# Output projection of the wide self-attention: 24 fp16 part products replaced by 8 fp32 matmuls

**Trace summary.** The page is one execution under the profiler, slowest core; times in us unless marked ns, Lnnn a source line. Parts: engine busy times, 40 slices in busy tenths (PEclk is TensorE's granted clock), DMA queues, the critical chain, the costliest instruction groups (busy, mean ns, idle before and its releaser), DMA issues. The chain is left out here.

```text
span 1136.8 us, 45007 instructions; the slowest of 8 cores (1132.2 to 1136.8 us)
## 1 busy us (share of the span) xinstructions
PE 962.7 (85%) x17873; PEld 742.3 (65%) x17873; DVE 901.2 (79%) x2122; ACT 793.6 (70%) x1894; POOL 746.2 (66%) x899
## 2 busy tenths in 40 slices
PE   3899998799999999976899989898897664898795
PEld 3677777677777777755666666666674221686684
DVE  2677889988887787754899999999995798764694
ACT  2566776666666666642888888888885985686673
POOL 1677776667777777643988888888875530894341
PEclk9899999999999999995899999999998998799798
DMA  5610000000000000000000000000000000000000
GB/s 149 156 20 3 3 3 3 3 3 3 3 3 3 3 3 3 3 1 14 24 22 24 21 23 24 21 23 20 23 15 2 1 0 1 2 2 2 2 5 20
DMA packets 38834, 18.73 MB, mean 16 GB/s; under 512 B 16291, under 2 KB 38118, under 8 KB 38630
## 3 DMA queue, kind: packets, MB, share of 16 engines
q1 hardware_dynamic: 38196, 15.79, 5.6%
q10 hardware_dynamic: 434, 0.07, 0.0%
HBM read 15.32 MB, written 0.52 MB: 14 GB/s over the span
## 5 line engine op out<-in xcount | busy, mean ns | idle before, releaser
L875 POOL TENSOR_TENSOR sa_sc<-sa_sc,sa_mx 128x1024 f32<-128x1024 f32 x64 | 123.8, 1934 | 83.6 <-DVE sa_mx L779 83.6
L720 ACT ACTIVATE sa_sc<-sa_sc 128x1024 f32<-128x1024 f32 x64 | 67.6, 1057 | 129.8 <-POOL sa_sc L875 129.8
L881 POOL TENSOR_TENSOR sa_sc<-sa_sc,sa_rs 128x1024 f32<-128x1024 f32 x64 | 121.8, 1903 | 47.8 <-DVE sa_rs L790 47.8
L1496 POOL TENSOR_TENSOR ca_sc<-ca_sc,ca_mx 128x1024 f32<-128x1024 f32 x64 | 121.7, 1902 | 7.8 <-DVE ca_mx L1428 7.7
L672 PE MATMUL sa_misc<-w_a_wo,sa_oT 128*128 128x128 f16 x1536 | 98.1, 221 | 17.4 <-DVE sa_oT L796 17.4
L619 PE MATMUL sa_qq<-sa_xT,w_a_wq 128*128 128x128 f16 x1536 | 110.5, 223 | 0.0
L672 PEld LDWEIGHTS sa_misc<-w_a_wo,sa_oT 128*128 128x128 f16 x1536 | 87.1, 98 | 31.2 <-DVE sa_oT L796 30.3
L619 PEld LDWEIGHTS sa_qq<-sa_xT,w_a_wq 128*128 128x128 f16 x1536 | 96.3, 102 | 3.7
L796 DVE SCALAR_TENSOR_TENSOR sa_oT<-sa_oo,sa_oT 128x512 f16<-128x512 f32 x128 | 82.0, 682 | 7.8 <-ACT sa_oT L734 7.8
L1507 POOL TENSOR_TENSOR ca_kz<-ca_kT,w_constant 128x512 f32<-128x512 f32 x64 | 66.8, 1043 | 31.7 <-ACT ca_kT L1358 31.5
L1423 DVE TENSOR_TENSOR ca_sc<-ca_ss,ca_mask 128x512 f32<-128x512 f32 x128 | 81.9, 682 | 6.7 <-PE ca_ss L1295 6.4
(11 more groups left out here) (311 smaller groups left out, 2721.4 us busy)
## 6 DMA issues: line engine op xcount, KB each, us to landing
ca_contextT<-in_ctx_dram SPq DMA_DIRECT2D x64, 64.0 KB, 2.0
w_x<-in_x_dram SPq DMA_DIRECT2D x7, 512.0 KB, 9.0
ca_mask<-in_mask_BxSxS_ff_dram SPq DMA_DIRECT2D x64, 32.0 KB, 1.8
w_h<-in_L_attn_Wq_dram SPq DMA_DIRECT2D x1, 512.0 KB
w_h<-in_L_attn_Wout_dram SPq DMA_DIRECT2D x1, 512.0 KB
raw_x_wq<-in_L_xattn_Wq_dram SPq DMA_DIRECT2D x1, 512.0 KB
raw_x_wk<-in_L_xattn_Wk_dram SPq DMA_DIRECT2D x1, 512.0 KB
raw_x_wv<-in_L_xattn_Wv_dram SPq DMA_DIRECT2D x1, 512.0 KB
```

The costliest lines, as they stand in the source:

```text
L875: pool.tensor_tensor(v, v, bcast(mx[:, t % 2, :], 2, S), ALU.subtract).then_inc(shifted, 1)
L881: pool.tensor_tensor(v, v, bcast(rs[:, t % 2, :], 2, S), ALU.mult).then_inc(prob_done, 1)
L1496: pool.tensor_tensor(sc[:, ring % 4, :, :], sc[:, ring % 4, :, :], bcast(mx[:, s, :], 2, S), ALU.subtract).then_inc(shifted, 1)
```

**Old kernel.**

| what | value |
|---|---|
| time, median of 3 runs | 1140.45 us |
| the profiled execution: its time / its span | 1138.87 us / 1136.8 us |
| busy TensorE, VectorE, ScalarE, GpSimd | 962.7, 901.2, 793.6, 746.2 us |
| the first attention stage | about 15 to 513 us of the span |
| from 240 to 360 us: busy TensorE, VectorE, ScalarE, GpSimd | 114.66, 96.13, 82.03, 86.78 us of 120 |
| the 24 matmuls of `output` (L672), all tiles | 1536 records, 98.1 us busy |
| `outT_low` (L796), all tiles | 128 records, 82.0 us busy, 682 ns each |
| `outT` (L734), all tiles | 128 records, 69.5 us busy, 596 ns each |

**Reference program.**

```python
q = (x @ Wq).reshape(B, N, h, dh).transpose(0, 2, 1, 3) * scale
kv = x @ Wkv
k, v = (kv[..., :dh], kv[..., dh:])
sim = jnp.einsum('bhid,bjd->bhij', q, k)
...
attn = jax.nn.softmax(sim, axis=-1)
out = jnp.einsum('bhij,bjd->bhid', attn, v)
out = out.transpose(0, 2, 1, 3).reshape(B, N, h * dh)     # 1024 wide
return out @ Wout + bout                                  # Wout: 1024 x 128
```

**Change tried.**

`oT` is kept unsplit in fp32 and `Wout` is used as it was loaded, in fp32. `output` becomes 8 fp32 matmuls in one accumulation. The low part's two VectorE instructions per tile are gone, and so are the scale factors, the fp16 copies of `Wout` and the splitting of `Wout` in the setup. The order of the other pieces stays.

```diff
-    k["a_wo2"] = early("a_wo2", [P, 2, 8, D], F16)
...
-                 (k["a_wv"][:, :], [k["a_wv2"][:, n, :] for n in range(2)]),
-                 (k["a_wo"][:, :, :], [k["a_wo2"][:, n, :, :] for n in range(2)])]
+                 (k["a_wv"][:, :], [k["a_wv2"][:, n, :] for n in range(2)])]
...
-        oT = sb("oT", [P, 2, 2, 2, 4, P], F16)
+        oT = sb("oT", [P, 2, 2, 4, P])
...
                 def attend(t, ring):
                     after(pe, p_done, t, per=2)
-                    after(pe, olo_done, t, 1, per=2)
+                    after(pe, o_done, t, 1, per=2)
...
                 def output(t, ring):
                     s = t % 2
-                    after(pe, olo_done, t, per=2)
+                    after(pe, o_done, t, per=2)
                     pe.wait_ge(kv_done, min(t + 6, NT))
                     pe.wait_ge(xlo_done, min(t + 7, NT))
                     after(pe, x_done, t, 1)
                     for c in range(8):
-                        for n, (a, b) in enumerate(PARTS):
-                            last = pe.matmul(y_psum_at, oT[:, s, b, c % 2, c // 2, :], k["a_wo2"][:, a, c, :],
-                                             start=c == 0 and n == 0, stop=c == 7 and n == 2)
+                        last = pe.matmul(y_psum_at, oT[:, s, c % 2, c // 2, :], k["a_wo"][:, c, :], start=c == 0, stop=c == 7)
                     last.then_inc(y_psum, 1)
...
                     for u in range(2):
-                        act.activation(oT[:, t % 2, 0, u, :, :].rearrange("p m i -> p (m i)"), oo[u][:, :], ACT.Copy,
-                                       scale=O_SCALE).then_inc(ohi_done, 1)
+                        act.activation(oT[:, t % 2, u, :, :].rearrange("p m i -> p (m i)"), oo[u][:, :], ACT.Copy).then_inc(o_done, 1)
...
-                def outT_low(t, ring):
-                    for u in range(2):
-                        dve.wait_ge(ohi_done, 2 * t + u + 1)
-                        dve.scalar_tensor_tensor(out=oT[:, t % 2, 1, u, :, :].rearrange("p m i -> p (m i)"), in0=oo[u][:, :], scalar=O_SCALE,
-                                                 in1=oT[:, t % 2, 0, u, :, :].rearrange("p m i -> p (m i)"),
-                                                 op0=ALU.mult, op1=ALU.subtract).then_inc(olo_done, 1)
...
-                    dve.scalar_tensor_tensor(out=tile_of(X, t), in0=y_psum_at, scalar=1.0 / (W_SCALE * O_SCALE), in1=xb[:, t % 2, :],
-                                             op0=ALU.mult, op1=ALU.add).then_inc(x_done, 1)
+                    dve.tensor_tensor(tile_of(X, t), y_psum_at, xb[:, t % 2, :], ALU.add).then_inc(x_done, 1)
...
                 skewed(dve, NT, [(0, measure), (0, aggregate), (9, residual), (6, sums), (2, xT_low), (6, invert), (4, bias),
-                                 (8, outT_low), (4, row_max), (2, spread_bias), (0, weights_parts), (0, ffn_weights), (0, value_biases)], 8)
+                                 (4, row_max), (2, spread_bias), (0, weights_parts), (0, ffn_weights), (0, value_biases)], 8)
```

More of the change, by code:

```diff
@@ L562, in wide_self_attention @@
         exp_done, sum_done, inv_done, prob_done = sem("exp"), sem("row_sum"), sem("inverse"), sem("probs")
-        p_psum, p_done, o_psum, ohi_done, olo_done = sem("probsT_psum"), sem("probsT"), sem("outT_psum"), sem("outT_high"), sem("outT_low")
+        p_psum, p_done, o_psum, o_done = sem("probsT_psum"), sem("probsT"), sem("outT_psum"), sem("outT")
         y_psum, xb_done, x_done = sem("y_psum"), sem("x_plus_bias"), sem("x")
```

**Forecast.** VectorE's ring bounded ordinary turns, VectorE alone the 16 weight turns; TensorE would limit afterwards at 7.08 us. Gains of 19.5 us, 5 us and 2 to 3 us, together 27 us, gave 1113 us, between 1102 and 1128 us.

**Effect.** The edit saved 2.2% of the run time.

The kernel now takes 1115.32 us, the median of four runs, against 1140.63 us for the kernel before in the same comparison: a ratio of 0.9778, with a 95% interval from 0.9759 to 0.9797, some 25 us less. The median holds one disturbed run of 1138.05 us, which the ratio leaves out; the other three lie between 1114.64 and 1115.49 us.

What follows compares the result with a forecast made beforehand.

Steps and rivals of the forecast that it cites:

- a ring through VectorE, GpSimd and ScalarE: First attention, ordinary turns: 7.18 us from one exponential to the next, with TensorE nearly full; TensorE becomes the limit afterwards.
- The ring without the low part: First attention: removing VectorE's 1.28 us per turn leaves the path through VectorE, GpSimd and ScalarE about 5.9 us.
- TensorE's turn of 7.08 us: First attention: TensorE's own work of about 6.70 us plus 0.38 us for the fp32 output matmuls, limiting everywhere.
- The rival: Output projection: fp32 piece stays near 3.6 us, TensorE needs 8.8 us a turn, about 1220 us; chance of slower 0.07.
- Sixteen weight turns: First attention, turns with weight work: 16 turns fall from 8.3 to 7.08 us, giving 19.5 us.
- In the 16 turns with weight work VectorE alone limits: First attention: these turns take 8.37 us, of which TensorE idles 1.67 us waiting for the residual.
- A weight turn without the low part: First attention: removing VectorE's 1.28 us leaves a turn with weight work some 6.9 us.
- The step from ordinary turns: First attention: some 47 turns without weight work fall from 7.18 to 7.08 us, giving 5 us.
- The last turns and the shorter setup: End of first attention, where the low part sits between attention and output, and setup: together 2 to 3 us.
- The later stages keep their time: Stages after the first attention: code and time unchanged, so no gain or loss there.

**Why the prediction came out near, and which of its steps failed.**

The forecast was 1113 us in a range from 1102 to 1128 us; the kernel took 1115.3 us. The main cause of the gain: VectorE no longer makes the low part of oT (the attention's outcome), 1.28 us in every turn of the loop over the tiles, which stood in the path that set the turn. Its going also ended a conflict between VectorE and GpSimd in eight turns, which makes up some 9 to 10 of the 25 us (below). With only those instructions removed (and their part of the result left out) the kernel took 1092.7 us, a ratio of 0.960 to the kernel before, some 45 us less. With only the matmuls changed to fp32, and VectorE as busy as before, it took 1149.7 us, a ratio of 1.011, some 12 us more. The change as a whole gives 25 us because the first more than pays for the second. That the forecast came within some 2 us of the measured time is partly luck: it had 7.4 us too much for one group of turns and about 5 us too little for the rest.

- **That the turn without weight work was a ring through VectorE, GpSimd and ScalarE, and that TensorE limits afterwards: right, as far as tested.** The turn went from 7.18 to 7.07 us. VectorE now waits 2.01 us a turn for the projection, and with the fp16 matmuls kept and the low part gone the turn fell on to 6.62 us. With the low part's work kept and the fp32 matmuls in, it was 7.20 us: what held the old turn was not TensorE. The ring without the low part was forecast at 5.9 us; no run shows its length, only that it is not above 6.62 us.
- **TensorE's turn of 7.08 us, as 6.70 us of work plus 0.38 us for fp32: right in sum (7.07 us), by two small errors that cancel, which is luck.** The work is 6.62 us without waits. The fp32 piece costs 0.44 us more, 1.88 us against 1.44 us from its start to the next piece's. The forecast had halved 3.78 us, measured at half the clock, which still held the last matmul's latency, and it took the fp16 side from 1.51 us, with its latency too.
- **The rival, that the fp32 matmuls are bound by weight loads or accumulation and not by the clock, and the kernel goes to some 1220 us: ruled out.** Eight such matmuls took 3.78 us at a granted clock of 0.50 (1.2 GHz) and 1.95 us at 1.00 (2.4 GHz).
- **Sixteen weight turns (those in which ScalarE and VectorE also split a later stage's weights) from 8.3 to 7.08 us, worth 19.5 us: wrong.** Only eight turns were that long; in the others the turn was about 7.3 us. The two stretches gave 1.8 and 10.3 us, 12.1 us in all. The rows of two neighbouring turns had been read, 8.37 us apart, and multiplied (as 8.3 us) by the count of a loop in the code. The same instruction's sixteen durations (nine of 0.41 to 0.42 us, seven of 2.11 us) would have shown two kinds of turn.
- **"In the 16 turns with weight work VectorE alone limits": wrong.** In eight of them VectorE was held, not full. In seven the weight instruction began 0.06 us after GpSimd's shift (the subtraction of the row maximum) and ended 0.27 us after it, 2.11 us instead of 0.42 us; in the eighth an instruction on seven columns took 1.87 us in the same way. The residual and TensorE waited behind. With the weight instruction moved one turn later and behind the residual, and no work taken away (the one on seven columns then took 0.15 us, ahead of the shift), the kernel took 1126.9 us, a ratio of 0.991, 10.5 us less; the stretch with the eight long turns fell from 73.5 to 64.8 us, against 63.2 us in the new kernel. So some 9 to 10 us of the gain are the end of that hold in the path, which this change brought about by letting the row maximum and the shift start earlier: ScalarE's half of the weight work now ends 1.7 us into the shift, so that the instruction begins 0.15 us before the shift's end, takes 0.44 us, and the residual is in time.
- **A weight turn without the low part "some 6.9 us" for VectorE: wrong in its working, near by luck.** 8.37 less 1.28 us is 7.09 us. With only the low part gone most of these turns took 6.94 us, 1.44 us less than 8.38 us, while the weight instruction, whose hold the forecast did not know, went from 2.11 to 0.68 us.
- **The step from ordinary turns, 5 us: right** (5.3 us, in 40 turns and not 47; 0.9 us of it is a single turn of 8.12 us in the kernel before).
- **The last turns and the shorter setup, 2 to 3 us: too small.** The last six turns alone gave 3.6 us on the slowest cores, 3.1 us in the mean; there each tile goes from attention through ScalarE and VectorE to the projection with nothing beside it.
- **"The later stages keep their time": off by 2 us.** After the last residual the cores take 2.1 us less on average, and the first residual comes 1.5 us earlier. No run isolates either. In all five kernels measured both differ by 1.6 to 4.4 us from core to core, so how much of them is the change stays open. With the end of the stage they made up for more than half of what the weight turns lacked.

**What to carry to other kernels.**

Price a change of precision on every engine that it touches: splitting into fp16 parts saved TensorE 0.44 us a turn here, and cost VectorE 1.28 us in a ring that was the tighter one. Before multiplying a turn by its count, look at how one instruction's durations spread over all its appearances: here two values for one shape meant a conflict, not a cost. And where an instruction is held by another engine, look at who waits behind it: moving it behind the one that others wait for was worth 10.5 us here, with nothing removed.

**What the runs showed of the hardware.**

In these kernels the VectorE instruction on the weights, which has two SBUF inputs, did not share with GpSimd's shift when it started behind it, but was held to its end. Its end lies 0.27, 0.29, 0.28 and 0.29 us after the end of the shift in the kernel before, the new one, the one with the low part's work kept beside fp32 matmuls, and the one with the piece moved, wherever it started (lengths 2.11, 0.44, 2.11 and 1.57 us). With only the low part gone it is 0.28 us at a length of 0.68 us. When VectorE started first, its instruction took 0.42 us and GpSimd's shift 2.02 us instead of 1.90 us, with 0.26 us of the two in common. The fp32 TENSOR_SCALAR on seven columns was held in the same way (1.87 us, against 0.16 us in the new kernel), while the pair that reads PSUM and one SBUF tensor (the bias) took 1.22 to 1.23 us in the turns looked at, though it ran under GpSimd's normalisation. The Trainium skill, page "SBUF — State Buffer", section "Who interferes with whom", states this rule: the pair of ports that both engines share is locked for a whole instruction, the later one blocks fully, and issue order decides who. The traces agree with it in that the order of the starts decided, and in VectorE's hold; that GpSimd was blocked fully is not shown by the 0.11 to 0.12 us. What weighs here is the leverage: an order decided by some 0.1 us switched turns of 7.3 us to 8.4 us, and the fp32 matmuls alone, with VectorE's work kept, were enough to switch it for all sixteen.

Eight 128 x 128 fp32 matmuls in one sum ran at 0.235 us each (1.88 / 8), against 0.060 us for an fp16 one (1.44 / 24): 3.9 times. The Trainium skill, page "FP8 and Floating Point Precision", section "TensorE Precision Notes", speaks of four passes through the array for true fp32, and the ratio agrees with it.
